# Expert bias and gelu moved from VectorE plus ScalarE to ScalarE alone, with a new instruction order

## What was changed

The `up` step of VectorE is taken out. ScalarE gets an `up` step that waits for the unit's PSUM bank and applies bias and gelu in one activation per block of 256 columns, two per unit, writing `hx`; the in-place gelu over 1,024 columns and its semaphore are gone, and `down` waits for the `up` units themselves. The SCHEDULE is new as a whole: it has no gelu steps, 2 W steps where there were 20, and all other steps in a new order.

```diff
-W0.w0 W0.w1 W0.w2 W0.w3 W0.w4 W0.w5 W0.w6 A0.proj A1.proj A0.gf A0.kt A0.pt0 A1.gf A0.gp A1.kt A1.pt0 A1.gp W0.w7
-W0.w8 A0.y0 A0.y1 A0.pt1 A0.dv A1.y0 A1.y1 A0.yt0 A0.yt1 A0.kty0 A0.kty1 A0.kty2 A0.ht0 W0.w9 W0.w10 A0.ht1 A1.pt1
...
-M2.down14 M2.down15 M2.end0 M3.up0 M3.up1 M3.up2 M3.gelu0 M3.up3 M3.up4 M3.gelu1 M3.up5 M2.end1 M3.up6 M3.up7 M3.up8
-M3.up9 M3.gelu2 B3.gt M3.up10 M3.up11 M3.gelu3 M3.gelu4 M3.up12 M3.gelu5 M3.up13 M3.up14 M3.up15 M3.gelu6 M3.b2
-M3.down0 M3.gelu7 M3.down1 ...
+A0.proj A1.proj A0.gf A0.kt A0.pt0 A1.gf A0.gp A1.kt A1.pt0 A1.gp A0.y0 A0.y1 A0.pt1 A1.y0 A1.y1 A1.pt1 A0.dv A0.yt0
+A0.yt1 A0.kty0 A1.dv A1.yt0 A1.yt1 A0.kty1 A0.kty2 A1.kty0 A1.kty1 A1.kty2 A0.ht0 A0.ht1 A0.ht2 A1.ht0 A1.ht1 A1.ht2
...
+B0.pr2 A3.pt0 B0.nh2 B0.lg A3.gp B0.gate B0.gt M0.up0 M0.up1 B1.x1c B1.nht A3.y0 A3.y1 A3.pt1 B1.pqk A3.dv A3.yt0
+A3.yt1 M0.up2 A3.kty0 A3.kty1 M0.up3 A3.kty2 A3.ht0 M0.up4 M0.up5 A3.ht1 A3.ht2 M0.up6 A3.ok0 A3.ok1 A3.softmax0
+A3.softmax1 M0.up7 M0.up8 B1.sc0 ...
+M2.down12 M2.down13 B3.gate M2.down14 M2.down15 M2.end0 M2.end1 M3.up0 M3.up1 M3.up2 M3.up3 M3.up4 M3.up5 M3.up6
+M3.up7 M3.up8 M3.up9 B3.gt M3.up10 M3.up11 M3.up12 M3.up13 M3.up14 M3.up15 M3.b2 M3.down0 M3.down1 ...
@@ tensor: down
                 if t == 0:
-                    pe.wait_ge(s_h_ready, nth(m, NE, e + 1))
+                    pe.wait_ge(s_h_raw, nth(m, NU, 2 * e + 2))
@@ vector
-            def up(m, u):
-
-                e, pair = divmod(u, 2)
-                if u == 0 and first(m):
-                    dve.wait_ge(s_expert_consts_in, 16 * N_EXPERT_CONSTS)
-                dve.wait_ge(s_f1_ps, nth(m, NU, u + 1))
-                if u == 0 and not first(m):
-                    dve.wait_ge(s_y_ps, nth(m - 1, NU, NU))
-                for k in range(2):
-                    f = 2 * pair + k
-                    last = V.tensor_scalar(hx[:, e, f, :], bank[6 + (u + 1) % 2][:, k * N:(k + 1) * N],
-                                           fc1bs[:, e * FC + f:e * FC + f + 1], None, ALU.add)
-                last.then_inc(s_h_raw, 1)
@@ scalar
-            def gelu(m, e):
-
-                act.wait_ge(s_h_raw, nth(m, NU, 2 * e + 2))
-                X.activation(hx[:, e].rearrange("p f n -> p (f n)"), hx[:, e].rearrange("p f n -> p (f n)"), ACT.Gelu)\
-                    .then_inc(s_h_ready, 1)
+            def up(m, u):
+
+                e, pair = divmod(u, 2)
+                if u == 0 and first(m):
+                    act.wait_ge(s_expert_consts_in, 16 * N_EXPERT_CONSTS)
+                act.wait_ge(s_f1_ps, nth(m, NU, u + 1))
+                if u == 0 and not first(m):
+                    act.wait_ge(s_y_ps, nth(m - 1, NU, NU))
+                for k in range(2):
+                    f = 2 * pair + k
+                    last = X.activation(hx[:, e, f, :], bank[6 + (u + 1) % 2][:, k * N:(k + 1) * N], ACT.Gelu,
+                                        bias=fc1bs[:, e * FC + f:e * FC + f + 1])
+                last.then_inc(s_h_raw, 1)
```

More of the change, by code:

```diff
@@ L65 @@
 SCHEDULE = """
-W0.w0 W0.w1 W0.w2 W0.w3 W0.w4 W0.w5 W0.w6 A0.proj A1.proj A0.gf A0.kt A0.pt0 A1.gf A0.gp A1.kt A1.pt0 A1.gp W0.w7
-W0.w8 A0.y0 A0.y1 A0.pt1 A0.dv A1.y0 A1.y1 A0.yt0 A0.yt1 A0.kty0 A0.kty1 A0.kty2 A0.ht0 W0.w9 W0.w10 A0.ht1 A1.pt1
-A0.ht2 A0.ok0 A0.ok1 A1.dv A1.yt0 A1.yt1 A1.kty0 A0.softmax0 W0.w11 A1.kty1 A1.kty2 A0.softmax1 A0.qet0 W0.w12 A0.qet1
-A1.ht0 A1.ht1 A1.ht2 A0.r0 A0.r1 A1.ok0 A1.ok1 A1.softmax0 A1.softmax1 A0.ov0 A0.ov1 A0.og A1.qet0 A1.qet1 W0.w13
-A1.r0 A0.ot W0.w14 A1.r1 A1.ov0 A0.pr A0.x1 A2.proj A1.ov1 A2.gf A1.og A2.kt A2.pt0 A1.ot A1.pr A2.gp A1.x1 B0.x1c
@@ L71 @@
[L71 to L90, removed]
@@ L91 @@
-M2.up13 B2.gt M2.up14 M2.up15 B3.tr0 B3.tr1 M2.gelu6 M2.b2 M2.down0 M2.gelu7 M2.down1 M2.down2 B3.at M2.down3 M2.down4
-M2.down5 M2.down6 B3.pr2 M2.down7 M2.down8 B3.nh2 M2.down9 M2.down10 B3.lg M2.down11 M2.down12 M2.down13 B3.gate
-M2.down14 M2.down15 M2.end0 M3.up0 M3.up1 M3.up2 M3.gelu0 M3.up3 M3.up4 M3.gelu1 M3.up5 M2.end1 M3.up6 M3.up7 M3.up8
-M3.up9 M3.gelu2 B3.gt M3.up10 M3.up11 M3.gelu3 M3.gelu4 M3.up12 M3.gelu5 M3.up13 M3.up14 M3.up15 M3.gelu6 M3.b2
-M3.down0 M3.gelu7 M3.down1 M3.down2 M3.down3 M3.down4 M3.down5 M3.down6 M3.down7 M3.down8 M3.down9 M3.down10 M3.down11
@@ L96 @@
-M3.down12 M3.down13 M3.down14 M3.down15 M3.end0 M3.end1
+A0.proj A1.proj A0.gf A0.kt A0.pt0 A1.gf A0.gp A1.kt A1.pt0 A1.gp A0.y0 A0.y1 A0.pt1 A1.y0 A1.y1 A1.pt1 A0.dv A0.yt0
+A0.yt1 A0.kty0 A1.dv A1.yt0 A1.yt1 A0.kty1 A0.kty2 A1.kty0 A1.kty1 A1.kty2 A0.ht0 A0.ht1 A0.ht2 A1.ht0 A1.ht1 A1.ht2
+A0.ok0 A0.ok1 A1.ok0 A1.ok1 A0.softmax0 A0.softmax1 A0.qet0 A1.softmax0 A0.qet1 A0.r0 A1.softmax1 A1.qet0 A1.qet1
+A0.r1 A0.ov0 A1.r0 A1.r1 A0.ov1 A1.ov0 A1.ov1 A0.og A1.og A0.ot A1.ot A0.pr A1.pr A0.x1 A2.proj A1.x1 A2.gf B0.x1c
@@ new lines @@
+A2.kt A2.pt0 A2.gp B0.nht A2.y0 A2.y1 A2.pt1 W0.w0 B0.pqk A2.dv A2.yt0 A2.yt1 A2.kty0 A2.kty1 A2.kty2 A2.ht0 A2.ht1
+A2.ht2 A2.ok0 A2.ok1 A2.softmax0 A2.softmax1 A2.qet0 W0.w1 B0.sc0 B0.sc1 B0.sc2 B0.sc3 B0.sc4 B0.sc5 B0.sc6 B0.sc7
+B0.sc8 B0.sc9 B0.sc10 A2.qet1 B0.sc11 A2.r0 B0.mt A2.r1 A2.ov0 A2.ov1 B0.s0 A2.og B0.s1 B0.s2 B0.s3 B0.s4 B0.av0 B0.s5
+B0.s6 A2.ot B0.s7 B0.s8 B0.av1 B0.s9 A2.pr B0.s10 B0.av2 B0.s11 A2.x1 A3.proj B0.av3 B0.tr0 B0.tr1 B0.at A3.gf A3.kt
+B0.pr2 A3.pt0 B0.nh2 B0.lg A3.gp B0.gate B0.gt M0.up0 M0.up1 B1.x1c B1.nht A3.y0 A3.y1 A3.pt1 B1.pqk A3.dv A3.yt0
@@ new lines @@
+A3.yt1 M0.up2 A3.kty0 A3.kty1 M0.up3 A3.kty2 A3.ht0 M0.up4 M0.up5 A3.ht1 A3.ht2 M0.up6 A3.ok0 A3.ok1 A3.softmax0
+A3.softmax1 M0.up7 M0.up8 B1.sc0 B1.sc1 A3.qet0 B1.sc2 B1.sc3 B1.sc4 M0.up9 B1.sc5 B1.sc6 B1.sc7 A3.qet1 B1.sc8 B1.sc9
+B1.sc10 A3.r0 B1.sc11 M0.up10 M0.up11 M0.up12 B1.mt A3.r1 M0.up13 A3.ov0 M0.up14 M0.up15 B1.s0 B1.s1 A3.ov1 B1.s2
+M0.b2 B1.s3 B1.s4 B1.av0 B1.s5 B1.s6 M0.down0 B1.s7 B1.s8 B1.av1 B1.s9 B1.s10 B1.av2 B1.s11 A3.og M0.down1 B1.av3
+B1.tr0 B1.tr1 M0.down2 B1.at B1.pr2 M0.down3 M0.down4 A3.ot B1.nh2 M0.down5 B1.lg M0.down6 M0.down7 M0.down8 B1.gate
@@ new lines @@
+M0.down9 M0.down10 B1.gt B2.x1c M0.down11 M0.down12 B2.nht M0.down13 B2.pqk M0.down14 M0.down15 A3.pr A3.x1 B3.x1c
+M1.up0 M1.up1 M1.up2 M1.up3 M1.up4 M1.up5 M1.up6 B3.nht M1.up7 M0.end0 M1.up8 M1.up9 M1.up10 B2.sc0 B2.sc1 B2.sc2
+B2.sc3 B2.sc4 B2.sc5 B2.sc6 B2.sc7 B2.sc8 B2.sc9 B2.sc10 B2.sc11 M1.up11 M1.up12 M0.end1 M1.up13 B2.mt B3.pqk M1.up14
+M1.up15 B2.s0 B2.s1 M1.b2 M1.down0 M1.down1 B2.s2 M1.down2 M1.down3 B2.s3 B2.s4 M1.down4 B2.av0 B2.s5 M1.down5 B2.s6
+B2.s7 B2.s8 B2.av1 B2.s9 B2.s10 B2.av2 B2.s11 B3.sc0 B3.sc1 B3.sc2 B3.sc3 B3.sc4 B2.av3 B3.sc5 B3.sc6 B3.sc7 M1.down6
@@ new lines @@
+B3.sc8 B3.sc9 B3.sc10 M1.down7 B3.sc11 M1.down8 B2.tr0 M1.down9 B2.tr1 B3.mt M1.down10 M1.down11 B2.at M1.down12
+B2.pr2 B3.s0 M1.down13 B3.s1 B3.s2 M1.down14 B3.s3 B3.s4 B3.av0 B3.s5 B3.s6 B2.nh2 M1.down15 M1.end0 B3.s7 B3.s8
+B3.av1 B3.s9 B3.s10 B2.lg M1.end1 B3.av2 B3.s11 M2.up0 M2.up1 B3.av3 B2.gate M2.up2 M2.up3 M2.up4 M2.up5 M2.up6 M2.up7
+M2.up8 M2.up9 M2.up10 M2.up11 M2.up12 M2.up13 B2.gt M2.up14 M2.up15 B3.tr0 B3.tr1 M2.b2 M2.down0 B3.at M2.down1
+M2.down2 M2.down3 M2.down4 M2.down5 M2.down6 B3.pr2 M2.down7 M2.down8 B3.nh2 M2.down9 M2.down10 B3.lg M2.down11
@@ L97 @@
+M2.down12 M2.down13 B3.gate M2.down14 M2.down15 M2.end0 M2.end1 M3.up0 M3.up1 M3.up2 M3.up3 M3.up4 M3.up5 M3.up6
+M3.up7 M3.up8 M3.up9 B3.gt M3.up10 M3.up11 M3.up12 M3.up13 M3.up14 M3.up15 M3.b2 M3.down0 M3.down1 M3.down2 M3.down3
+M3.down4 M3.down5 M3.down6 M3.down7 M3.down8 M3.down9 M3.down10 M3.down11 M3.down12 M3.down13 M3.down14 M3.down15
+M3.end0 M3.end1
 """
@@ L354, in build @@
         s_h_raw = sem("h_raw")
-        s_h_ready = sem("h_ready")
         s_y_ps = sem("y_ps")
@@ L1230, in _ @@
                 ("B", "pr2"): pr2, ("B", "nh2"): nh2, ("B", "lg"): lgs, ("B", "gate"): gate, ("B", "gt"): gt,
-                ("M", "b2"): b2, ("M", "up"): up, ("M", "down"): down, ("M", "end0"): end, ("M", "end1"): centre_m})
+                ("M", "b2"): b2, ("M", "down"): down, ("M", "end0"): end, ("M", "end1"): centre_m})
         @block.scalar
@@ L1357, in _ @@
                 ("B", "nht"): nht, ("B", "mt"): mt, ("B", "s"): exps, ("B", "av"): av, ("B", "at"): at_, ("B", "nh2"): nh2,
-                ("B", "lg"): lgs, ("M", "gelu"): gelu})
+                ("B", "lg"): lgs, ("M", "up"): up})
         @block.gpsimd
```

## The program it belongs to

```python
x = layernorm(x + gated_linear_attention(x))        # 8 heads, 64 slots, chunked over 256 tokens
nx = layernorm(x); x = x + causal_attention(nx)     # 16 heads of width 8
nx2 = layernorm(x)
w = dense_gates(top2(nx2 @ gate_W))                 # 8 experts, 2 of them with a weight above zero
for e in range(8):                                  # all 8 are computed
    h = gelu(nx2 @ fc1_w[e].T + fc1_b[e])           # 512 hidden units
    out += (h @ fc2_w[e].T + fc2_b[e]) * w[:, e]
return layernorm(residuals + out)
```

## The kernel as it stood

| | before |
|---|---|
| times of three executions | 403.01, 404.17, 430.21 us (median 404.17) |
| the profiled execution's own time | 401.35 us |
| its span, slowest core (core 3) | 399.6 us (cores 395.6 to 399.6) |
| busy: TensorE matmul / weight load | 326.0 us (82%) / 250.5 us (63%) |
| busy: VectorE / ScalarE / GpSimd | 256.8 (64%) / 151.8 (38%) / 86.5 us (22%) |
| the chain that ended last | PE 51%, VectorE 30%, ScalarE 5%, GpSimd 5% |
| in that chain, the line of the bias adds, L1192 | 6% |
| mean granted TensorE clock, core 3 | 0.912 of full speed |

### Profiler output for the unedited kernel

One profiled execution on the slowest core, in us unless ns is written; L12 is line 12 of the kernel. 1 busy time (PEld: TensorE's weight loads), 2 busy tenths in 40 slices (PEclk: granted clock), 3 DMA queues, 4 the chain that ended last, 5 costly groups with the idle time before them and its releaser, 6 DMA issues.

```text
span 399.6 us, 7018 instructions; the slowest of 8 cores (395.6 to 399.6 us)
## 1 busy us (share of the span) xinstructions
PE 326.0 (82%) x2844; PEld 250.5 (63%) x2844; DVE 256.8 (64%) x693; ACT 151.8 (38%) x200; POOL 86.5 (22%) x127
## 2 busy tenths in 40 slices
PE   5759979756878898389889987498799999988894
PEld 5427657633645755247558677464588977986594
DVE  0542877454758434779996258789839587668843
ACT  1793032063201064524417730040693479232400
POOL 2846044282211043202200301800000000000000
PEclk9977998695968779689999989999999999999999
DMA  7200000002960000004200000330330000000000
GB/s 196 34 2 0 2 3 2 15 13 82 281 142 5 4 16 0 0 2 51 29 2 4 2 0 0 47 34 2 48 49 0 5 16 2 0 2 0 13 2 13
DMA packets 11100, 11.18 MB, mean 28 GB/s; under 512 B 892, under 2 KB 10300, under 8 KB 10812
## 3 DMA queue, kind: packets, MB, share of 16 engines
q1 hardware_dynamic: 11068, 10.74, 13.1%
HBM read 6.97 MB, written 0.52 MB: 19 GB/s over the span
## 4 chain that ended last, share of the span: by engine, by line
PE 51%; DVE 30%; ACT 5%; POOL 5%; issue 3%; SPq 3%; DMA 2%; POOLq 0%; DVEq 0%
PE ps L502 48%; DVE hx L1192 6%; DVE nmax_attn L1101 5%; SPq L472 2%; DMA Qst_attn<-parts_attn 1%; SPq L470 1%; DVE nh_attn L894 1%; ACT pT_attn L1318 1%; DVE arena L987 1%; POOL arena L1444 1%; POOL fc2s L1444 1%; POOL arena L1429 1%; DMA k_proj<-in_k_proj 1%; DVE acc L1204 1%; ACT L1255 1%
## 5 line engine op out<-in xcount | busy, mean ns | idle before, releaser
L502 PE MATMUL ps<-arena 64*64 64x64 f32 (+11 forms) x890 | 58.1, 264 | 6.2 <-DVE arena L915 3.8
L502 PE MATMUL ps<-fc2s,hx 128*128 128x128 f32 x512 | 63.2, 279 | 0.0
L1192 DVE TENSOR_SCALAR hx<-ps,fc1bs 128x256 f32<-128x256 f32 x128 | 54.8, 478 | 11.8 <-PE ps L502 11.8
L502 PEld LDWEIGHTS ps<-fc2s,hx 128*128 128x128 f32 x512 | 60.7, 195 | 0.4 <-issue 0.2
L502 PEld LDWEIGHTS ps<-arena 64*64 64x64 f32 (+5 forms) x890 | 41.1, 147 | 18.4 <-issue 12.0
L502 PE MATMUL ps<-nx2T_attn,fc1s 128*128 128x256 f32 x192 | 48.8, 395 | 2.0 <-DVE hx L1192 1.5
L502 PEld LDWEIGHTS ps<-nx2T_attn,fc1s 128*128 128x128 f32 x192 | 35.2, 196 | 11.3 <-DVE hx L1192 6.3
L1351 ACT ACTIVATE hx<-hx 128x1024 f32<-128x1024 f32 x32 | 33.0, 1053 | 21.9 <-DVE hx L1192 21.8
L1204 DVE SCALAR_TENSOR_TENSOR acc<-ps,gatesm,acc 128x128 f32<-128x128 f32 x64 | 21.8, 347 | 27.0 <-PE ps L502 26.9
L502 PE MATMUL ps<-k_masks 128*128 128x256 bf16 (+1 forms) x96 | 31.6, 329 | 0.0
L1318 ACT ACTIVATE pT_attn<-ps 128x512 f32<-128x512 f32 x36 | 20.5, 597 | 18.7 <-PE ps L502 18.5
(11 more groups left out here) (312 smaller groups left out, 544.4 us busy)
## 6 DMA issues: line engine op xcount, KB each, us to landing
fc1s<-in_fc SPq DMA_DIRECT2D x1, 2048.0 KB, 10.1
fc2s<-in_fc SPq DMA_DIRECT2D x1, 2048.0 KB, 15.8
Qst_attn<-parts_attn SPq DMA_DIRECT2D x18, 64.0 KB
Kst_attn<-parts_attn SPq DMA_DIRECT2D x18, 64.0 KB
arena<-arena SPq DMA_DIRECT2D x12, 64.0 KB
k_gates<-in_k_gates SPq DMA_DIRECT2D x1, 517.0 KB, 5.7
out_dram<-xo SPq DMA_DIRECT2D x4, 128.0 KB, 1.8
arena<-in_x_T SPq DMA_DIRECT2D x3, 128.0 KB, 2.2
```

Source lines behind the costliest of these rows:

```text
L502: return nc.tensor.matmul(o, l, r, start=start, stop=stop, skip_group_check=onto)
L1192: last = V.tensor_scalar(hx[:, e, f, :], bank[6 + (u + 1) % 2][:, k * N:(k + 1) * N], fc1bs[:, e * FC + f:e * FC + f + 1], None, ALU.add)
```

## Timing with the edit

The edit saved 3.3% of the run time.

The changed kernel takes 390.15 us (median of 4 runs, 390.01 to 390.27), beside 403.93 us for the kernel before. The ratio is 0.9666 with a 95% interval of 0.9647 to 0.9685: 3.3% faster, some 13.5 us. Times here are medians of all executions of a kernel, and the ratios leave out those in which one die ran behind at a lower clock, such as the 430.21 us of the kernel before, whose other three have a median of 403.69 us. The profiled execution took 390.23 us.

A forecast was written before the change was run, and what follows sets the result against it. Where up units run alone, VectorE emptying and TensorE refilling PSUM banks in turn was the bound, neither full. Gains there, in mixed stretches and at the start, less table loads: 6 us off some 403.5, about 398 us, range 388 to 409.

The forecast's parts named there:

- mixed stretches: Where expert units run among attention work, VectorE is rid of 55 us, part of it on the chain: 3 us gained.
- The ring: Up units alone: two units in 1.87 us, not 2.10; last sequence gains 2 to 3 us, two before about 1.5 each.
- The table loads: ScalarE's switches between exp and gelu, 1.28 us each: some ten remain, most hidden in idle time, about 3 us lost.
- The start and the unused matmuls: Seven unused steps before the first projection hold TensorE 3 us; dropping them gains 2 us, perhaps as much lost later.
- The other side: ScalarE's activation 566 ns, unit 1.13 us, switches 6 to 8 us, lost clock: 412 us; 0.23 for over 2% slower.

## Looking back

### Why the prediction had the direction right and the size wrong

**The whole.** The prediction said 398 us, 5.5 us less than before, with a range of 388 to 409 us. The measured 390.15 us lies in the range, but the gain, some 13.5 us (ratio 0.9666, 0.9647 to 0.9685), is more than twice the forecast.

**The main cause.** The experts' bias adds left VectorE's queue, and the new order uses the time this frees for attention work that TensorE was waiting for. Both are needed. With VectorE given the wait and two operations of 479 ns with an unused result at each up unit again (an up unit is TensorE's filling of one PSUM bank with hidden units of an expert), in the new order and with all else as changed, the kernel takes 407.3 us: 17 us more, all of the gain and some. Neither half does it alone: the new order with the bias adds still on VectorE takes 416.6 us (ratio 1.028). The old order with ScalarE doing bias and gelu takes 428.6 us (1.058), and 404.2 us (0.997, 0.992 to 1.001) when its table switches are taken away by putting exp for gelu. The 13.5 us can't be split into a share of the order and one of the division of work.

**The step that failed: mixed stretches.** The prediction gave 3 us for VectorE's relief where expert units run among attention work, "of which part stood on the chain", and took 3 us off again for table loads. Measured from the traces, the stretch from 177 to 319 us gained 9.3 us net. In its first part (103 us before, 95 us after) TensorE stood 16.5 us without work before and 9.3 after; with VectorE's load put back, 16.3 us again, and TensorE's own work took 5.4 us longer there at a lower granted clock (0.95 and 0.86 in the two long stretches, 1.00 and 0.94 without the load). The step priced what VectorE's adds took on the chain. It did not price what waits behind them in VectorE's queue: with the wait for TensorE put back at each up unit and no work at all, the kernel took 400.0 us, 10 us more; at most some 4 of these are the wait itself, most of the rest goes with a lower clock of TensorE. Nor did it price the order: with VectorE relieved, table switches away and the old order kept, TensorE stood 16.2 us without work, as before.

**The ring was mis-sized the other way.** Where up units run alone, TensorE fills one bank while the other is emptied, in turn. The prediction took a unit on ScalarE as 0.66 us, from a copy of 380 ns, and the two-unit ring as 1.87 us, worth 5 to 6 us over three sequences. The activation took 471 ns, the unit 0.85 us and the ring 2.06 us against 2.10 before; behind 319 us, where two sequences' up units run mostly alone, the gain is 0.9 us. The same trace had shown 566 ns for an activation with scale and bias from memory; half-way between 380 and 566 would have been 473. The Trainium skill, "ScalarE: Activation LUTs", section "What ACT_TABLE_LOAD costs", says that each such operand adds about 93 ns and that neighbours overlap by about 93 ns; the trace agrees, with 91 ns for the bias and 92 ns of overlap (twice 471 less 850).

**The table loads were sized about right.** Some ten switches and 3 us lost were forecast; of eleven loads past 170 us three stand on the chain, 3.8 us, where none did before. (A fourth, at 93 us, is on the chain also when the new order is taken with the old division of work, so it is the order's.) That it stayed at three is the new order's doing: the old one has 18 there, 23.1 us, once ScalarE does bias and gelu.

**The start and the unused matmuls.** The forecast was that leaving out seven unused steps gains 2 us at the start, and that perhaps as much is lost later. TensorE's first projection started 1.7 us earlier (5.59 us, when its weights had arrived, against 7.25 us), but the normed input of the first attention part was read 1.6 us later (102.0 against 100.4 us), and the lead at 177 us is 1.1 us. Leaving out 18 of the 20 unused steps in the old kernel gave 0.6%.

**The other side.** The prediction's way to 412 us, a bias read at 566 ns with switches and lost clock, did not happen here: the activation took 471 ns. Its other two parts were seen where order and division of the work didn't fit each other: switches cost some 25 us in the old order with ScalarE doing bias and gelu, and TensorE's work took 5.4 us longer at a lower clock with VectorE's load put back, though not in the early part for which the prediction feared it.

**Not tried.** Which of the moved steps matter, beyond those seen in the second sequence's attention part, was not separated, nor whether another order would suit the old division as well.

### What to carry to other kernels

When work leaves an engine whose queue is strictly in order, price what stands behind it in that queue, its wait included, and not only its busy time on the chain; look at how long the bounding engine stands without work in each stretch. Change the order with it: the same move took the kernel from 403.9 to 428.6 us in the old order, and from 416.6 to 390.2 us in the new. If the move puts an activation function into a ring, count the table switches that then stand on the path, and group the function's units between the others.

### What the runs showed of the hardware

TensorE's speed fell behind a stretch without work of 3.2 us, and not behind one of 1.6 us at the same place. Between the up units at 172 us and the transposes that open the attention part of the second sequence, TensorE was without work for 1.63 us in the kernel after (2.00 us in the kernel before), and its matmuls behind ran on at the same speed, at a granted clock of 1.00 (columns start us, us, instruction and idle before):

```profile
175.12 0.41 PE L691 MATMUL ps<-k_gates,nh_attn 128*128 128x128 f32 x2 [1.63 <-DVE nh_attn L890]
175.46 1.08 PE L498 MATMUL ps<-arena 128*64 128x256 f32 x8
176.91 1.13 PE L498 MATMUL ps<-nxT_attn,k_attn 128*128 128x256 f32 x4 [0.36 <-ACT nxT_attn L1282]
```

With VectorE waiting at each up unit the gap was 3.20 us, and on core 6 the same matmuls took nearly twice as long, down from the 2.4 to the 1.2 GHz level (granted clock 1.00 from 174 to 176 us, 0.50 from 178 to 188 us):

```profile
176.94 0.66 PE L691 MATMUL ps<-k_gates,nh_attn 128*128 128x128 f32 x2 [3.20 <-DVE nh_attn L890]
177.53 1.97 PE L498 MATMUL ps<-arena 128*64 128x256 f32 x8
179.43 2.08 PE L498 MATMUL ps<-nxT_attn,k_attn 128*128 128x256 f32 x4
```

On core 1 of the same execution the gap was 3.19 us, the speed fell only with the third of these groups, and the clock was back at 1.00 by 182 us. The two cores' spans differ by 5.6 us, and 4.3 of them arise here, between the reads of nxT (176.30 and 177.64 us) and of mT (208.97 and 214.61 us). The gap need not be the whole cause: on all three cores the clock had been at 0.50 from 165 to 170 us, and core 6 was the last to come back from it (0.77 from 172 to 174 us, where the other two had 1.00).

A table load does not always run ahead of the data. In the kernel before, the load ahead of the last sequence's gelus ran at 357.30 us and the first gelu at 364.50 us. In the kernel after, the same load began at 349.66 us, behind 3.12 us without work, when TensorE's matmuls of the last `down` units had ended (344.87 and 4.71, so 349.58 us). The load ahead of the second sequence's first up unit, at 246.33 us, stood 3.50 us in the same way; these two make nearly all of the 6.7 us of idle time before the six loads of this line. Neither cost time here: the load was over at 350.94 us, and the up unit's first matmuls (350.82 and 1.15) only at 351.97. The first up unit of each later sequence waits for its own matmuls and for the last `down` unit ahead of its activation, the gelu has one wait. That this is why was not tested.

A switch of table cost about 1.3 us in all here: in the chain of the old order with the new division an activation ended at 342.82 us (341.25 and 1.57), the load began at 342.83 and the next activation at 344.13 us.
